# Other slots for the twelve loads of the next batch's query and key stacks

## What was changed

Two tables name the slots of the loads. The query loads go from 33, 34, 35, 36, 37, 38 to 33, 35, 36, 37, 39, 40, and the key loads from 39, 41, 43, 45, 47, 49 to 41, 43, 45, 49, 53, 57, counted from the first slot of the batch before. Loads of the first batch, ahead of the slots, stay as they were.

```diff
+Q_LOADS = (33, 35, 36, 37, 39, 40)
+K_LOADS = (41, 43, 45, 49, 53, 57)
...
                 for i in range(6):
 
-                    if due_batch(n, 33 + i):
-                        load_q(2 * due_batch(n, 33 + i), i)
-                    if due_batch(n, 39 + i * 2):
-                        load_k(due_batch(n, 39 + i * 2), i)
+                    if due_batch(n, Q_LOADS[i]):
+                        load_q(2 * due_batch(n, Q_LOADS[i]), i)
+                    if due_batch(n, K_LOADS[i]):
+                        load_k(due_batch(n, K_LOADS[i]), i)
                     if due_batch(n, QT * NH + 1 + i):
                         load_q(2 * due_batch(n, QT * NH + 1 + i) + 1, i)
```

## What the kernel has to compute

```python
rk, rv = embK[idx], embV[idx]     # idx: clip(k - q, -64, 64) + 64
logits = einsum('bhqd,bhkd->bhqk', q, k) + einsum('bhqd,qkd->bhqk', q, rk)
w = softmax(logits)
out = einsum('bhqk,bhkd->bhqd', w, v) + einsum('bhqk,qkd->bhqd', w, rv)
s = out_by_rows @ Wo.T + bo
g = silu(fp4_ffn(xn))             # gate, up, silu, down, each quantized
x + s * g
```

## Where the time went without the edit

| what | value |
|---|---|
| median of 3 runs | 497.68 us (494.12 to 497.87) |
| the profiled execution | 498.71 us, span in the trace 496.7 us |
| TensorE, weight load | 396.6 us (80%), 313.9 us (63%) |
| ScalarE | 369.9 us (74%) |
| VectorE, GpSimd | 321.7 us (65%), 318.0 us (64%) |
| DMA | 66.52 MB, mean 134 GB/s, dynamic queue 50.4% of 16 engines |
| skew write, from issue to landing | 4.3 us, 64 times, 256 KB |
| window load, from issue to landing | 4.0 us for 512 KB, 3.6 us for 384 KB |

### Profiler output for the unedited kernel

How to read it: one execution, slowest core, us unless ns; L and a number is a source line. 1 busy time by engine, 2 the same in 40 slices (tenths; PEclk the granted TensorE clock), 3 DMA queues, 4 the chain that set the end, 5 groups by cost and what they waited for, 6 DMA issues and landing times.

```text
span 496.7 us, 16710 instructions
## 1 busy us (share of the span) xinstructions
PE 396.6 (80%) x6431; PEld 313.9 (63%) x6431; DVE 321.7 (65%) x935; ACT 369.9 (74%) x733; POOL 318.0 (64%) x400
## 2 busy tenths in 40 slices
PE   3413786989889897898898997989689889898883
PEld 1102564777668585777677684777567677777662
DVE  6798377576657576675647477775657566858531
ACT  2202797887788986989779986888698887979760
POOL 5564564667485866867675858776576766576453
PEclk9999898999999999999999999999999999999997
DMA  6586654467655353376746363576635344444200
GB/s 174 141 155 141 158 165 115 123 157 182 152 128 154 103 151 117 122 211 161 152 112 168 86 168 108 150 181 156 126 113 166 94 134 135 144 124 139 61 13 17
DMA packets 93195, 66.52 MB, mean 134 GB/s; under 512 B 4988, under 2 KB 92862, under 8 KB 93118
## 3 DMA queue, kind: packets, MB, share of 16 engines
q1 hardware_dynamic: 93118, 65.47, 50.4%
HBM read 42.25 MB, written 23.21 MB: 132 GB/s over the span
## 4 chain that ended last, share of the span: by engine, by line
PE 37%; ACT 16%; DMA 13%; POOL 12%; issue 12%; DVE 7%; SPq 1%; DVEq 0%; POOLq 0%; ACTq 0%
PE p_t L1086 10%; PE p_pv L1188 7%; DMA d_skew<-d_rows 6%; ACT lrow L694 6%; ACT pT L702 5%; PE p_s L1160 5%; PE p_m L1250 4%; PE p_rv L1211 3%; DMA win<-d_skew 3%; POOL d_rows L562 3%; POOL steps L559 2%; PE p_m L1263 2%; DMA k_st<-d_parts 2%; PE p_m L1086 2%; PE p_m L1124 2%
## 5 line engine op out<-in xcount | busy, mean ns | idle before, releaser
L919 DVE CUSTOM_DVE_ANT_1 lrow<-p_s,win 128x512 f32<-128x512 f32 x240 | 164.5, 686 | 128.8 <-PE p_s L1160 116.0
L694 ACT ACTIVATE lrow<-lrow,mins 128x512 f32<-128x512 f32 x256 | 187.8, 734 | 3.7 <-DVE mins L919 3.6
L1086 PE MATMUL p_t<-ident,lrow 128*128 128x128 f32 x1024 | 158.6, 277 | 30.4 <-ACT pT L702 28.1
L702 ACT ACTIVATE pT<-p_t 128x512 f32<-128x512 f32 x256 | 155.1, 606 | 2.3 <-PE p_t L1086 2.3
L1086 PEld LDWEIGHTS p_t<-ident,lrow 128*128 128x128 f32 x1024 | 117.8, 141 | 56.0 <-issue 26.8
L1160 PE MATMUL p_s<-k_st,q_st 96*128 96x128 bf16 (+1 forms) x640 | 100.2, 255 | 11.0 <-DVE mins L919 5.6
L562 POOL TENSOR_TENSOR d_rows<-d_rows,steps 128x512 f32<-128x512 f32 x64 | 82.9, 1295 | 5.0
L559 POOL TENSOR_TENSOR steps<-band,d_rows 128x512 f32<-128x512 f32 x64 | 68.0, 1063 | 19.7 <-ACT d_rows L710 19.4
L1188 PE MATMUL p_pv<-pT,vv 128*9 128x128 f32 x2048 | 69.9, 278 | 0.7 <-ACT pT L702 0.7
L1160 PEld LDWEIGHTS p_s<-k_st,q_st 96*128 96x128 bf16 x640 | 48.6, 98 | 26.4 <-issue 8.0
L1188 PEld LDWEIGHTS p_pv<-pT,vv 128*9 128x9 f32 x2048 | 50.1, 91 | 12.6 <-issue 8.6
(11 more groups left out here) (144 smaller groups left out, 590.9 us busy)
## 6 DMA issues: line engine op xcount, KB each, us to landing
d_skew<-d_rows SPq DMA_DIRECT2D x64, 256.0 KB, 4.3
win<-d_skew SPq DMA_DIRECT2D x32, 512.0 KB, 4.0
win<-d_skew SPq DMA_DIRECT2D x32, 384.0 KB, 3.6
d_parts<-qk_parts SPq DMA_DIRECT2D x12, 224.0 KB, 3.1
k_st<-d_parts SPq DMA_DIRECT2D x8, 336.0 KB
k_st<-d_parts SPq DMA_DIRECT2D x8, 224.0 KB
d_parts<-qk_parts SPq DMA_DIRECT2D x12, 128.0 KB, 3.3
q_st<-d_parts SPq DMA_DIRECT2D x16, 96.0 KB
```

The costliest lines, as they stand in the source:

```text
L694: act.activation(lrow[:, n % LRING, :], lrow[:, n % LRING, :], ACT.Exp, bias=mins[:, n % 8:n % 8 + 1], scale=-1.0).then_inc(a_p, 1)
L702: act.activation(pT[:, n % PRING, :, :].rearrange("p a b -> p (a b)"), p_t[n % 2][:, :], ACT.Copy)\
L919: dve.tensor_tensor_reduce(halves[0], halves[1], rel, -1.0, BIG, ALU.add, ALU.min, mins[:, n % 8:n % 8 + 1]).then_inc(v_l, 1)
L1086: return pe.transpose(dst, src, ident[0:rows, 0:rows])
```

## A guess before measuring

TensorE was taken to set the pace, ScalarE close behind, with loads holding up the queue that feeds the windows. Regaining a fifth of 3.44 us in each of three batches gave 497.7 - 2.1 = 495.6 us, range 490.0 to 500.0.

## Timing with the edit

About level: a run takes 0.5% more time than it did.

The changed kernel takes 498.3 us (median of 22 runs, 495.62 to 504.96); the kernel before, timed beside it, 496.9 us (22 runs, 492.55 to 504.25). The ratio is 1.005, with a 95% interval of 1.0027 to 1.0072: slower by half a per cent, about 2.5 us.

What follows compares the result with a forecast made beforehand.

Steps and rivals of the forecast that it cites:

- The direction: Whole kernel: faster, 497.7 to 495.6 us; faster by over 1% at 0.24, within 1% 0.65, slower by over 1% 0.11.
- The step that failed: Key loads in three batches: thinned from one in two slots to one in four, giving a 2 us gain.
- 3.44 us of waiting: First batch's load stretch, chain of waits: 1.37, 1.07 and 1.00 us charged to nothing, some perhaps late windows or rows.
- the crowding there: Slots 50 to 57: moved loads will crowd the skew writes, making full recovery to 487.4 us unlikely; no separate size.
- The rival for a slower kernel: Slot 64: key stack comes late, costing 2.8 us a batch, 506 us; slower by over 1% given 0.11.
- a stretch of 16 us with loads in it: Second batch's loads: TensorE busy 14.70 of 16 us at DMA share 0.77, so loads do not plainly hold it up.

## Review

### Why the prediction was wrong

**The direction.** It forecast 495.6 us, a gain of 2.1 us; the kernel became 0.5% slower (ratio 1.005; 498.3 us against 496.9 beside it). The time lies in its range of 490 to 500, the sign does not.

**The step that failed** is the gain: that thinner key loads, with fewer right behind a skew write, would give back a fifth of 3.44 us of waiting in each batch. (SyncE writes the relative scores of four slots to DRAM, the skew write, and reads them back as a window, which VectorE adds to the scores.) Of the 3.44 us, 2.37 end when VectorE begins 0.11 us after a window has landed, and through the other 1.07 VectorE works on something else. So the part that the queue could touch was waiting for windows, and the sum had no price for loads behind a window load. On SyncE's queue there is no free place: what isn't issued between a skew write and its window load is issued between that window load and the next skew write. The change moves two query loads of 64 KB, and on balance 336 KB of key loads, from the first place to the second. In the profiles, groups of slots that VectorE begins 0.1 us after their window's landing went from 11 to 17 of the 24 that the three batches have between slots 36 and 64, and the slots 32 to 64 took 5.3 us more over three batches, in an execution of 503.11 us, where the forecast had 2.1 us less. The sum also put the query loads' new slots at nothing, without a reason, and they alone cost 0.51%.

**What the runs showed as the cause.** The moved loads cost time, and the query loads by themselves are enough for it: in their new slots, with the key loads left in the old ones, they make the kernel 0.51% slower (0.14 to 0.88%), all of the loss of the change. Moving only the third of them from behind a skew write to behind the next window load costs 0.39% (0.13 to 0.66%), moving only the sixth 0.46% (0.20 to 0.73%), and five query loads behind one window load 0.97% (0.60 to 1.34%). So the main cause that the times show is the new slots of the query loads, between a window load and the next skew write. That it is this place, and not any move, is not shown: the fifth load, 32 KB that went the other way, measured 0.19% (-0.17 to 0.54%), which does not set it apart. Nor can the key loads be left out. Alone they measured 0.36% (-0.04 to 0.76%), and the profiles show a place for them: with their early loads moved, the window of slot 44 landed after 5.2 us on the mean (12 batches in four profiles), against 4.2 with these loads in the old slots (21 batches in seven), and VectorE sat idle for 2.4 us ahead of slot 48, against 1.1. The parts add to more than the whole, within their intervals.

**How it costs.** The traces show one way. Where a window has no lead and it, or the skew write ahead of it, lands 2 us or more later, VectorE begins the next group late, TensorE runs dry, and then its clock is granted at the lower level. In a profile of the changed kernel the window of slot 44 took 5.61 us instead of 3.61, VectorE idled 3.02 us, TensorE 3.30 us, and for 3.4 us after that the granted clock was 0.50. Key loads had moved around that window, and the next skew write was issued 0.92 us behind it instead of 2.09; the traces do not tell the two apart. With five query loads behind one window load the next skew write took 6.5 us in one batch, its window 6.7, VectorE idled 3.88 us, and the clock fell again. The Trainium skill, page "TensorE: Matmul & The Clock Gate", section "HAM oscillation — how this bites in real kernels", tells of waits for DMA after which the next work starts at the low clock; these rows agree. The kernel before has such a piece too, at 246.9 us, but none near slot 48, where the two profiles of the changed kernel have it in five of six batches, right behind the late start. How much of the 0.5% is lower clock and how much plain waiting is not settled. Nor is it settled in which slots the query loads cost: the profiles of the kernels with one query load moved spread by as much as the effect.

**The late key loads.** Two key loads moved to slots 53 and 57 do hold up the windows in front of them (5.3 and 5.1 us instead of 3.4 and 3.3 in the first batch), as the prediction feared of the crowding there, though it feared for the skew writes. It costs nothing that could be measured: with these two moved alone the ratio was 0.9996 (0.9955 to 1.0036).

**The rival for a slower kernel** was a key stack too late for slot 64, at 506 us. It did not come: the only wait of TensorE for a key stack is at the kernel's start, 44 us in (5.0 us for its weight load, 5.6 before).

**What held.** The forecast took the change to be worth little either way, since a stretch of 16 us with loads in it does not hold TensorE up on the mean: 14.70 us busy before, 14.72 after. The effect is indeed 0.5%. But the argument looked at one stretch; over all the slots that hold moved loads the changed kernel's profile lost the 5.3 us above.

### What to carry to other kernels

Where one queue carries both the transfers that a consumer waits for and bulk loads in between, ask of each bulk load which transfer it stands behind and how much lead that one's consumer has; spreading the loads over more slots says nothing of that. Two key loads in late slots cost nothing that could be measured (0.9996), one of them behind a window that had 2.4 to 4.9 us of lead, and a single query load of 64 KB moved from behind a skew write to behind a window load cost 0.4 to 0.5%. Where effects are below 1%, one profile can show how a loss may arise but not how often it does: the repeated times attribute it.

### What the runs showed of the hardware

A transfer lands later when others are issued behind it on the same queue. The window of slot 52, with no load behind it, landed after 3.4 to 3.7 us in the kernel before and after 3.2 to 3.6 with the late key loads moved behind the skew writes; with 336 KB issued right behind it, in the kernel with two late key loads alone, it took 5.3 us in the first batch and 3.5 in the other two. The window of slot 56 shows it in every batch: over all profiles it landed after 3.2 to 3.5 us in the 21 batches with no load right behind it, and after 3.6 to 6.1 us in the 12 with 112 KB right behind it, which also had 336 KB behind the window before it. The Trainium skill, page "DMA: Bandwidth & Descriptors", section "Queues, rings and completion order", says that descriptors on each DMA engine are consumed in ring order, but that a later one may finish its write before an earlier one. The late landings agree with overlap of this kind, and for the window of slot 44 shown above the packets do overlap with those of the next skew write; that the window of slot 52 is late in one batch and not in the next is not explained by it.

Issuing costs time on the queue too: five query loads took SyncE 1.92 us in the second batch. It was not what held up the next skew write there: that went out 2.83 us after the window load ahead of it (220.24 against 217.41), and 2.96 us after it in the kernel before, with two loads between.
